# One program without barriers between attention, weight preparation and the token layers of a two-layer gated block

## The diff under test

The three blocks become one. The attention functions hand back what each engine still has to do for the last tiles, and the engines' lists in `tokens` go on from there without a barrier. The decay constants are computed by VectorE ahead of the first maximum. The sums of |w1| and |w2|, the ternary weights, the first rounding of chunks 0 and 1 and the first up product of chunk 0 are placed at the attention's last half heads (TensorE's list stops at half heads 482, 501 and 507 for them). The summaries are made in two parts, the tiles of chunk 0 first and the rest beside the front half of chunk 0. The weights of the expert layer are loaded after the ternary weights and after the last attention product, into regions of SBUF that attention has left, and split beside the front half of chunk 0; then all engines go on with step(0, 1, 2). Cut to its core:

```diff
-def prepare(nc, t, sb_out):
-
...
@@ -232,16 +62,13 @@
 PROBS = 12
 
 
-def attention(nc, t):
...
-            for m in range(-5, TILES + 3):
+            sp.dma_start(t["powers"][:, :, :], t["last_dram"]).then_inc(prep("in_last"), 16)
+            for m in range(-5, TILES):
...
+                if m == 29:
+                    for n in ("Win", "Wout"):
+                        sp.dma_start(t[n][:, :, :], t[n + "_dram"]).then_inc(prep("in_linear"), 16)
+            return store_inverse, load_ratio, store_pv
...
-            for m in range(-5, TILES + 4):
+            for m in range(-5, TILES - 1):
...
-            pool.wait_ge(sem("x_done"), TILES // 2)
...
+                if m == 28:
+                    t["constants"](pool)
+            return gain, add
...
-                if at == 9 and 4 <= m < 4 + len(weights):
-                    n = weights[m - 4]
-                    act.dma_start(nat[n][:, :, :], t[n + "_dram"]).then_inc(sem("weights_in"), 16)
+                if at == 9 and 4 <= m < 4 + len(early):
+                    dst, src = early[m - 4]
+                    act.dma_start(dst, src).then_inc(prep("early"), 16)
...
-            copy_pv(2 * TILES - 1)
-            act.wait_ge(sem("weights_in"), 16 * len(weights))
...
-            for n in range(HEADS_ALL // 2 + 48):
+            t["decayed"](dve)
+            for n in range(HEADS_ALL // 2):
...
                 if p == 1 and T >= 2 and T + 3 < TILES:
                     statistics(T + 3)
                 if p == 2 and T % 2 == 0 and 0 <= T // 2 - 3 < TILES // 2:
                     invert(T // 2 - 3)
...
+            def heads(start, end):
+                for i in range(start, end):
+                    if i < HEADS_ALL:
...
+            return heads
+
+        return {"sync": sync, "gpsimd": gpsimd, "scalar": scalar, "vector": vector, "tensor": tensor}
...
-def tokens(nc, t):
...
+def tokens(nc, t, ctx):
+
+    with ExitStack():
+        sem, att, prep = t["tok"], t["att"], t["prep"]
+        nat = t["nat"]
...
+            taken[0] += size
+            return t["main"][:, taken[0] - size:taken[0]]
...
+        a_hi, a_lo = halves(4), halves(4)
+        am = main(4 * 2 * 2 * N // 2).bitcast(BF16).rearrange("p (q s b n) -> p q s b n", q=4, s=2, b=2)
+        sil, gated, w0, w1, wc = (main(2 * N).rearrange("p (a b) -> p a b", b=N) for _ in range(5))
+        g1_hi, g1_lo, gc_hi, gc_lo = (halves(FT) for _ in range(4))
...
-        X = psum("X", [P, 4, 512])
-        Y = psum("Y", [P, 4, 512])
+        X, Y = t["bank"][:, 0:4, :], t["bank"][:, 4:8, :]
...
+        SPLIT = ("A1", "A3", "W1", "W3", "B1", "B3", "B2", "W2", "A2")
+        BY_POOL = ("W3", "B3")
+        BY_DVE = tuple(n for n in SPLIT if n not in BY_POOL)
+        wide, ones, part, tmp = (t[n] for n in ("wide", "ones", "part", "tmp"))
+        kvs, kvsT, uT, bcol, brow = (t[n] for n in ("z", "kvsT", "uT", "bcol", "brow"))
+        SUMMARIES = ((t["rest"], 8), (t["summ"], NB))
...
+        def constants(pool):
...
+        t["constants"] = constants
+
+        def decayed(dve):
+
...
+            V.memset(t["ones"][:, :], 1.0).then_inc(prep("ones"), 1)
+            link(V.memset(t["unit"][:, :], 1.0))
+            link(V.memset(wide[:, :], 0.0))
+            dve.wait_ge(att("expd"), 1)
+            link(V.tensor_scalar(tmp[:, 1:2], t["expd"][:, :], 1.0, None, ALU.add))
+            link(V.reciprocal(tmp[:, 2:3], tmp[:, 1:2]))
+            link(V.tensor_scalar(t["decays"][:, :], t["unit"][:, :], tmp[:, 2:3], None, ALU.mult))
...
+            dve.wait_ge(prep("in_last"), 16)
+            for b in range(2):
+                link(V.tensor_tensor(powers[:, b, :], powers[:, b, :], t["decays"][:, :], ALU.mult))
+            link(V.tensor_reduce(tmp[:, 5:7], powers[:, :, :], AX.X, ALU.add))
+            V.tensor_scalar(wide[:, 62:64], tmp[:, 5:7], 1.0 / S, None, ALU.mult).then_inc(prep("wide"), 1)
+
+        t["decayed"] = decayed
+        heads_of = attention(nc, t, ctx)
+        block = ctx.enter_context(nc.Block())
...
+            store_inverse, load_ratio, store_pv = heads_of["sync"](sp)
+
+            def load(n):
+                sp.dma_start(nat[n][:, :, :], t[n + "_dram"]).then_inc(prep("in_" + n), 16)
+
+            def store_summaries(k, first, end):
+                sp.wait_ge(prep("summ"), k + 1)
+                sp.dma_start(t["summ_dram"][first:end], SUMMARIES[k][0][first:end, :].unsqueeze(1).to_broadcast(
+                    [end - first, HEADS, D])).then_inc(prep("summ_out"), 16)
+
+            def summaries(e):
+                need(sp, "hq", e, CT)
+                for j in range(CT):
+                    src = t["summ_dram"][(e * CT + j) * 2:(e * CT + j) * 2 + 2, :, :].rearrange("b h l -> (b h) l")
+                    sp.dma_start(summ[:, j, :], src.unsqueeze(0).to_broadcast([DH, 2 * HEADS, D])).then_inc(sem("summ_in"), 16)
+
+            LAST = TILES // 2 - 1
+            sp.wait_ge(prep("ternary"), 2)
+            for n in ("W1", "W3", "A1"):
+                load(n)
+            store_inverse(LAST - 1)
+            load_ratio(LAST - 1)
+            sp.wait_ge(att("pv_done"), HEADS_ALL // 4)
+            for n in ("A3", "B1", "B3", "W2"):
+                load(n)
+            store_pv(LAST)
+            store_summaries(0, 0, 8)
+            sp.wait_ge(prep("summ_out"), 16)
+            summaries(0)
+            sp.wait_ge(prep("kvs"), 2)
+            load("A2")
+            store_inverse(LAST)
+            load_ratio(LAST)
+            store_summaries(1, 8, NB)
+            sp.wait_ge(prep("summ_out"), 32)
+
...
+            gain, add = heads_of["gpsimd"](pool)
...
+            LAST = TILES // 2 - 1
+            begin_rate(0)
+            begin_rounded(0)
+            add(LAST - 2)
+            begin_rate(1)
+            gain(LAST - 1)
+            begin_rounded(1)
+            hidden_rounded(0, 0)
+            add(LAST - 1)
+            for j in range(1, CT):
+                hidden_rounded(0, j)
+            need(pool, "ssq", 0, 4)
+            nc.gpsimd.tensor_tensor(sm[:, 9, :], sm[:, 8, :], powers[:, 1, :], ALU.pow).then_inc(sem("norm2"), 1)
+            gain(LAST)
+            low("W3")
+            rstd(0, "mv2", "rstd2", 1, shift=True)
+            need(pool, "xm", 0, 1)
+            nc.gpsimd.tensor_tensor(xchunk4(0), xchunk4(0), t["beta"][:, :].unsqueeze(1).to_broadcast([P, CT, D]),
+                                    ALU.add).then_inc(sem("xb"), 1)
+            rstd(0, "mv3", "rstd3", 4)
+            add(LAST)
+            low("B3")
+            rstd(0, "mv4", "rstd4", 5, shift=True)
+            need(pool, "gap", 0, 1)
+            nc.gpsimd.tensor_tensor(sm[:, 12, :], powers[:, 2, :], sm[:, 11, :], ALU.pow).then_inc(sem("exp_gap"), 1)
+            run(step)
...
+            copy_pv = heads_of["scalar"](act)
...
+            def split(*names):
+                for n in names:
+                    if n == "B2":
+                        act.wait_ge(prep("early"), 16 * len(t["early"]))
+                    else:
+                        act.wait_ge(prep("in_" + n), 16)
+                    if n == "W2":
+                        act.wait_ge(att("x_done"), TILES // 2)
+                    nc.scalar.copy(t[n + "_hi"], nat[n][:, :, :]).then_inc(prep("hi"), 1)
+
+            hidden(0, 0)
+            copy_pv(2 * TILES - 1)
+            for j in range(1, CT):
+                hidden(0, j)
+                hidden_turned(0, j - 1)
+            hidden_turned(0, CT - 1)
+            split("A1", "A3", "W1", "W3", "B1", "B3", "B2")
+            need(act, "xq", 1, 1)
+            normed(0, "rstd2", "xm")
+            split("W2", "A2")
+            normed(0, "rstd4", "z")
+            z_turned(0)
+            spread(0)
+            act.wait_ge(prep("lo_dve"), len(BY_DVE))
+            act.wait_ge(prep("lo_pool"), len(BY_POOL))
+            run(step)
...
+            def center(c):
+                need(dve, "neg_mean", c, 1)
+                need(dve, "xq", c, 0)
+                for j in range(CT):
+                    last = V.tensor_scalar(d4[:, j, :], xrow(c, j), sm[:, 7, j:j + 1], None, ALU.add)
+                last.then_inc(sem("centered"), 1)
...
+            def ternary(j, n, dst, out):
+                dve.wait_ge(prep("total"), 2)
+                chain(V.tensor_scalar(dst[:, :], t["bank"][:, 7, j:j + 1], 1.0 / (F1 * D), EPS, ALU.mult, ALU.max))
+                chain(V.reciprocal(tmp[:, 8 + j:9 + j], dst[:, :]))
+                chain(V.tensor_scalar(nat[n][:, :, :], nat[n][:, :, :], tmp[:, 8 + j:9 + j], ROUND, ALU.mult, ALU.add))
+                chain(V.tensor_scalar(nat[n][:, :, :], nat[n][:, :, :], -ROUND, 1.0, ALU.add, ALU.min))
+                V.tensor_scalar(out, nat[n][:, :, :], -1.0, None, ALU.max).then_inc(prep("ternary"), 1)
...
+            def low_half(n):
+                dve.wait_ge(prep("hi"), SPLIT.index(n) + 1)
+                V.tensor_tensor(t[n + "_lo"], nat[n][:, :, :], t[n + "_hi"], ALU.subtract).then_inc(prep("lo_dve"), 1)
+
```

(186 more changed lines are left out.)

218 lines of the change are left out of this document (117 added, 101 removed).

## The program it belongs to

```python
def _L0_xattn_ref(q, k, v, gamma):
    qk = jnp.einsum('bhdq,bhdl->bhql', qh, kh) * scale
    sm = jax.nn.softmax(qk, axis=-1)
    ret = jnp.einsum('bhql,bhdl->bhdq', sm, vh)
...
def bitlinear158(x, w):
    xn = simple_rmsnorm(x)
    xq = xn + jax.lax.stop_gradient(activation_quant(xn) - xn)
    wq = w + jax.lax.stop_gradient(weight_quant(w) - w)
    return jnp.einsum('bsd,od->bso', xq, wq)
h = bitlinear158(x, w1)
h = jax.nn.gelu(h, approximate=False)
return bitlinear158(h, w2)
...
def _L1_xattn_ref(Z, kv, decay, W_in, b_in, W_out, b_out, gamma, beta):
    x = jnp.einsum('btd,ed->bte', kv, W_in) + b_in
    ...
    _, states = lax.scan(scan_fn, s0, jnp.swapaxes(x, 0, 1))
    ...
    proj = jnp.einsum('btd,ed->bte', states, W_out) + b_out
    summary = jnp.mean(proj, axis=1, keepdims=True)
    y = Z + summary
...
    x1 = base1 + lora1
    x3 = base3 + lora3
    x2 = jax.nn.silu(x1) * x3
    down = x2 @ W2.T
...
    out = out + (down + lora2) * rw[:, k:k + 1]
```

## The kernel as it stood

| | before |
|---|---|
| median of 3 runs | 1439.86 us (1438.28 to 1446.71) |
| profiled execution | 1438.93 us, span 1436.9 us |
| granted TensorE clock, mean over the span | 0.944 |
| TensorE, VectorE, ScalarE, GpSimd busy | 85%, 68%, 52%, 44% of the span |

### Its profile

How to read it: one execution, slowest core, us unless ns; L and a number is a source line. 1 busy time by engine, 2 the same in 40 slices (tenths; PEclk the granted TensorE clock), 3 DMA queues, 4 the chain that set the end, 5 groups by cost and what they waited for, 6 DMA issues and landing times.

```text
span 1436.9 us, 24370 instructions
## 1 busy us (share of the span) xinstructions
PE 1216.7 (85%) x8932; PEld 583.0 (41%) x8932; DVE 974.5 (68%) x1786; ACT 740.1 (52%) x1262; POOL 632.9 (44%) x886
## 2 busy tenths in 40 slices
PE   1788788888884236998998998998998998999989
PEld 0232233333322123445445445445445445445435
DVE  6886788888814674576676677677587577468334
ACT  1586677888873233742642652652652652552221
POOL 6554566666323130461462362362353254254141
PEclk9997899999996556999999999999999999999999
DMA  6767877776622000000000000000000000000000
GB/s 177 193 176 225 224 210 203 201 207 190 161 70 99 15 15 1 1 15 16 1 15 16 1 16 13 4 15 1 16 16 1 15 16 1 16 16 1 15 0 16
DMA packets 73783, 93.73 MB, mean 65 GB/s; under 512 B 12097, under 2 KB 50498, under 8 KB 73410
## 3 DMA queue, kind: packets, MB, share of 16 engines
q1 hardware_dynamic: 72370, 85.62, 21.2%
q10 hardware_dynamic: 1296, 6.55, 1.6%
HBM read 60.70 MB, written 30.41 MB: 63 GB/s over the span
## 4 chain that ended last, share of the span: by engine, by line
PE 44%; DVE 7%; POOL 7%; issue 3%; ACT 2%; DVEq 0%; POOLq 0%
PE X L1327 39%; DVE gated L1075 2%; POOL sm L849 2%; DVE st L1064 1%; POOL weighted L865 1%; POOL mixed L871 1%; ACT sil L939 1%; PE Y L1418 1%; POOL x L917 1%; PE Y L1460 1%; PE Y L1479 1%; DVE x L1209 1%; ACT d L1000 1%; PE Y L1435 1%; DVE d L1203 1%
## 5 line engine op out<-in xcount | busy, mean ns | idle before, releaser
L599 DVE TENSOR_REDUCE neg_max<-s 128x4 f32<-128x1024 f32 x256 | 300.4, 1212 | 58.3 <-PE s L636 57.5
L548 ACT ACTIVATE probs<-s 128x512 f32<-128x512 f32 x512 | 280.4, 604 | 68.6 <-PE s L631 65.3
L1327 PE MATMUL X<-a_masked,area 128*128 128x512 bf16 x1344 | 303.8, 379 | 0.0
L631 PE MATMUL s<-area 50*128 50x256 bf16 x1024 | 180.8, 285 | 50.6 <-DMA area<-parts_scratch 13.4
L636 PE MATMUL s<-area 48*128 48x256 bf16 x1024 | 180.2, 296 | 34.2 <-DMA area<-parts_scratch 23.4
L1327 PEld LDWEIGHTS X<-a_masked,area 128*128 128x128 bf16 x1344 | 130.3, 98 | 152.0 <-DVE gated L1075 1.5
L1327 PE MATMUL X<-xT_hi,area 128*128 128x512 bf16 x576 | 173.2, 383 | 18.4 <-DVE gated L1075 18.4
L860 POOL TENSOR_TENSOR weighted<-gated,rw_rows 128x512 f32<-128x512 f32 x56 | 70.9, 1266 | 259.1 <-issue 150.7
L939 ACT ACTIVATE sil<-X 128x512 f32<-128x512 f32 x112 | 66.7, 596 | 227.7 <-PE X L1327 227.7
L660 PE MATMUL pv<-probs,area 128*32 128x256 f32 x2048 | 173.6, 413 | 0.3 <-ACT probs L548 0.3
L1075 DVE TENSOR_TENSOR gated<-sil,X 128x512 f32<-128x512 f32 x112 | 77.0, 687 | 135.5 <-ACT sil L939 134.2
(11 more groups left out here) (190 smaller groups left out, 2070.7 us busy)
## 6 DMA issues: line engine op xcount, KB each, us to landing
area<-parts_scratch SPq DMA_DIRECT2D x128, 192.0 KB
parts_scratch<-parts SPq DMA_DIRECT2D x32, 384.0 KB, 5.5
pv_scratch<-pv_sb SPq DMA_DIRECT2D x32, 256.0 KB
parts_scratch<-parts SPq DMA_DIRECT2D x32, 128.0 KB, 7.1
area<-in_values_dram SPq DMA_DIRECT2D x16, 256.0 KB, 5.6
area<-pv_scratch SPq DMA_DIRECT2D x16, 256.0 KB
area<-inverse_scratch SPq DMA_DIRECT2D x16, 256.0 KB
h<-summaries SPq DMA_DIRECT2D x32, 128.0 KB
```

The lines of the kernel that those rows point to most:

```text
L548: nc.scalar.activation(probs[:, i % PROBS, :, :].rearrange("p a q -> p (a q)"), s2[:, place_of_head[i] % 3, :], ACT.Exp, scale=SCALE).then ...
L599: nc.vector.tensor_reduce(neg_max[:, T % 2, :, h, :], s1[:, 2 * (n % 2):2 * (n % 2) + 2, :].rearrange("p b (m l) -> p b m l", m=2), AX.X, ...
L631: last = nc.tensor.matmul(s2[:, r % 3, k * D:(k + 1) * D], second[rows2, 1, k * P:(k + 1) * P], second[rows2, 0, :], start=True, stop=True)
L1327: last = mm(out, lhs[a], rhs[b], start=start and i == k == 0, stop=stop and 3 * i + k == n - 1, skip_group_check=True)
```

## A guess before measuring

Bound, where the change acts, by chains of dependent small steps, not an engine. First expert product 63 us earlier, decay constants 3 us, TensorE stalls 1 us: 1440 - 63 + 3 = 1380, then 1381 us; 8 in 10 between 1366 and 1398.

## On the chip

Faster: a run takes 4.0% less time than it did.

The changed kernel takes 1384.06 us, the median of 4 runs (1380.68 to 1388.41), against 1440.88 us of the kernel before (1438.28 to 1446.71). The ratio is 0.9602 with a 95% interval from 0.9561 to 0.9643, so 57 us are gone. The profiled execution took 1383.2 us, its span is 1381.5 us.

A forecast was written before the change was run, and what follows sets the result against it.

The forecast's parts named there:

- the decay constants ahead of the first maximum cost 3 us: At the kernel's start: VectorE, working there without a gap, computes the decay constants first, so attention starts some 3 us later.
- attention's last part gets 2 us longer: At attention's end: work placed there moves its end 2 us later, to 429, and the second up product to 431.5.
- chunk 0's chain, from its second up product to the first expert product, goes from 62.4 to 67.9 us: Exposed chain of 62.4 us: loses about 3.5 us (chunk 1's start), gains 9 us net (conversions, low halves, A2 load).
- the rest of attention stays as it is: Attention between its start and end: no term except 1 us for TensorE waiting in order for VectorE.
- the 875 us behind the first expert product stay: Everything behind the first expert product, at 562.2 us in the kernel before: 875 us, unchanged.
- The strongest way to a slower kernel: Long stretch behind: TensorE loses its rest, is granted 8% less clock, 70 us return, 1451 us; slower by over 1%: 0.03.

## Afterwards

### Why the prediction was right on the whole, with three terms mis-sized

The forecast was 1381 us, between 1366 and 1398; measured were 1384.06 us, 57 us below the kernel before.

**The main cause.** Between attention and the steady work of the chunks the kernel before had 135.0 us in which short dependent steps ran one after another: barriers, weight preparation, summaries, and chunk 0's front half. In the changed kernel this stretch is 80.9 us, 54.1 us less, which is the gain of 55.4 us in span but for 1.3 us. Two runs show what it consists of. With the preparation and the steps for attention's last rows put ahead of chunk 0's chain, the stretch grew from 80.9 to 104.7 us and the kernel took 1412.97 us: having them beside the chain is worth some 24 us against this order. Part of the 24 is a wait and not work, since ScalarE stood idle there for 25.6 us until GpSimd had added the last rows; how large that part is stays open. With attention left whole, so that ternary weights, first rounding and first up product come after it, the stretch grew to 102.3 us while attention's end got 4.4 us shorter, and the kernel took 1400.17 us: the start inside attention is worth 21 us and costs 4. The rest of the 54 us, some 9 us if the two add up, was not tried by itself, nor were the barriers; the kernel before stood without a busy TensorE from 427.2 to 451 us, for the last rows of attention, a barrier and the first steps behind it.

**Step: the decay constants ahead of the first maximum cost 3 us.** Right: the first maximum starts at 27.7 instead of 23.9 us, 3.8 us later.

**Step: attention's last part gets 2 us longer.** Too small: from the last maximum to the end of attention's products it went from 27.5 to 34.0 us, 6.5 us more. The waits of TensorE for other engines are the smaller part: the trace shows 1.7 us of them between 392 and 426 us. The larger part is the clock. It was 1.00 in this part before and 0.79 in the last 33 us now, a mixture of its two levels, with the lower one (1.2 GHz) in one piece:

```profile
392.00:399.00 7.00, 6.11 (x65) 1.89 (x63) 6.96 (x11) 6.52 (x15) 3.73 (x7) 1.00 0.14 52
399.00:413.00 14.00, 14.00 (x102) 4.10 (x104) 10.73 (x31) 9.16 (x18) 4.89 (x7) 0.51 0.28 81
```

```profile
394.75 0.64 PE L484 MATMUL bank<-main,area 128*32 128x256 f32 x8
...
401.78 1.08 PE L484 MATMUL bank<-main,area 128*32 128x256 f32 x8
```

Eight products of attention take 1.08 us there in place of 0.64, and the next eight follow at 403.34 us, after 1.56 us, where those before followed at 395.64 us, after 0.89; over 14 us that makes some 6 us, an estimate from these rows. With attention left whole this part was 29.6 us, and the clock fell there too, to 0.56, but for 7 us only. So the 4.4 us between the two are not the interruptions' own time alone. Why the clock falls there in the changed kernel and not in the one before stays open.

**Step: chunk 0's chain, from its second up product to the first expert product, goes from 62.4 to 67.9 us.** This was one of the two largest misses. The chain took 79.1 us (74.6 in a second trace of the same kernel, in which GpSimd did not have to wait 2.1 us for a transfer of attention's last rows). The forecast counted 9 us for the conversions net of hiding. What it left out is that VectorE and GpSimd hold each other up when VectorE works on two arrays in SBUF and GpSimd reads SBUF. In the changed kernel GpSimd's operations on 4 elements per partition took 1.63, 2.93 and 4.73 us in place of 0.20, 1.02 and 0.20, and four operations of VectorE took 6.88 us in place of 1.67. Without the nine subtractions for the low halves all had their short times and the chain took 60.1 us; with all nine kept but eight of them moved behind the other engine's short steps it took 66.9 us, close to what the forecast had given it, and the kernel 1375.13 us. So of the 14 to 19 us that the low halves cost, 8 to 12 came from where they stood. Some 2 us of the lengthening of VectorE's four operations came from GpSimd's additions for attention's last rows, for which the forecast had no term.

The Trainium skill states this in "SBUF — State Buffer", section "Who interferes with whom": VectorE's second read port is GpSimd's only one and is held as an exclusive lock, so that a VectorE instruction with two SBUF inputs contends with a GpSimd instruction that reads SBUF. By that rule each of these operations would be lengthened until the other engine's instruction ends. VectorE's agree: the third of its four ended at 473.83 + 3.80 = 477.63 us, behind a subtraction of GpSimd that ended at 477.34. GpSimd's were held longer: its 4-element operation started at 482.06 us, 0.12 us ahead of a subtraction of VectorE by the recorded starts, and ended at 486.79 us, when three subtractions were done (482.78 + 3.95 = 486.73).

**Step: the rest of attention stays as it is.** Missed, in the kernel's favour: from first to last maximum it took 363.7 instead of 375.8 us. The forecast did not look at what the change takes out of attention, the loads of the expert layer's weights. With four of them (3.67 MB) put back, read by nobody, this part took 381.0 us and the kernel 1393.98 us, against 359.8 us and 1384.84 us without them on the same chip. Between 105 and 265 us the granted clock was 0.88 with the loads and 0.88 in the kernel before, 0.96 and 0.97 without. TensorE waited for transfers for 20.8 us with the loads and for 10.5 without (25 to 385 us; 17.2 in the kernel before, 11.6 in the changed one), so later data is a part of it. How much the lower clock adds, and what lowers it, stays open.

**Step: the 875 us behind the first expert product stay.** Right: 874.7 before, 875.2 after. The strongest way to a slower kernel, a lower granted clock there because TensorE loses its rest, did not come: the clock was 0.99 in this stretch.

So the close total is partly luck: the chain was 11 us longer and attention's end 4.5 us longer than forecast, and attention up to the last maximum 12 us shorter. With the 3 us for the decay constants the forecast had the second up product at 434.5 us; it came at 427.2, and the long chain used that up.

### What to carry to other kernels

Where one phase ends with engines idle and the next begins with a chain of short steps, start the next phase's first tile inside the old one and put its one-time preparation beside the chain; here that took 54 of 135 us away. When work is laid beside a chain, look at which engine pairs meet: subtractions of two SBUF arrays on VectorE and GpSimd belong where the other engine has no short step of the chain. And count what leaves the old phase too: four loads that nobody needs yet cost about 9 us in attention.

### What the runs showed of the hardware

VectorE and GpSimd did not hold each other up in the same way. GpSimd stood behind several instructions of VectorE in a row: its 4-element operation that started at 482.06 us ended at 486.79 us, behind three subtractions of VectorE from 482.18 us on (0.67 us, and 3.95 us for two); and in the kernel with the preparation ahead of chunk 0's chain an operation on 64 elements took 5.70 us in place of 0.32 and ended at 462.59 us, behind five subtractions of VectorE that ended at 462.40 us. VectorE was held by one instruction of GpSimd at a time: its operations of 1.37, 1.48 and 3.80 us lay beside GpSimd instructions of 1.45, 1.32 and 3.76 us that began at 470.77, 472.30 and 473.58 us, and it got its turn between them.

Loads of a few megabytes, started by another engine, slowed a phase that waited little for transfers: with four loads more (3.67 MB) TensorE's waits for transfers went from 10.5 to 20.8 us, of 360, and VectorE got through 128 instructions between 105 and 265 us instead of 143, at a DMA share of 0.78 against 0.76.

The granted clock fell in a stretch in which TensorE was busy: in the changed kernel it was 0.51 from 399 to 413 us, with TensorE busy for all of the 14 us and for 6.1 of the 7 us before.
